# Context attention on one core: rounded parts and mask sums on ScalarE, remainders and a row added to x on VectorE, taken from GpSimd

## What was changed

GpSimd keeps the reciprocal roots of the layer norm, the paddings and the tables. ScalarE now makes the rounded parts of the plain context after the first tile of a batch, those of the dense weights after tiles 9 and 14, and the sums over the mask after every tile. VectorE makes the remainders: half of the plain context's after the first tile of a batch and half in the middle of the next, those of the dense weights after tiles 9 and 14; it adds the row b2 to X after tiles 10 and 13. The mask is summed with an accumulating copy instead of reduced with a minimum, and the flag compares the sums with the lengths of the stretches. The second load of dense weights moves two batches later in the list of transfers.

```diff
--- before.py
+++ after.py
@@ -430,10 +430,12 @@
 
 
         A = {k: sem("a_" + k) for k in (
-            "w_in", "wv_in", "wp", "passed", "nat_hi", "nat_lo", "w_hi", "w_lo", "pad", "ctxT_in", "nat_in", "ctx_hi", "ctx_lo",
+            "w_in", "wv_in", "wp", "nat_hi", "nat_lo", "w_hi", "w_lo", "pad", "ctxT_in", "nat_in", "ctx_hi", "ctx_lo",
             "qp", "qp_hi", "qp_lo", "csum", "s", "own", "nb", "exp", "norm", "t", "t_out_act", "t_out_dve", "u", "ut",
             "u_hi", "u_lo", "o", "o_hi", "o_lo")}
         TG = [(0, 4), (4, 4), (8, 4), (12, 1)]
+        DENSE_AT = [2 * QT + 1, 3 * QT + 2]
+        B2_AT = [2 * QT + 2, 3 * QT + 1]
         TB = [(4, 0), (5, 0), (0, 0), (7, KD * P)]
 
         def turned_probabilities(g, w=P):
@@ -482,9 +484,9 @@
                 load_plain(b)
                 if b + 1 < B:
                     load_turned(b + 1)
+                if b == B - 1:
+                    m_sync(sp, 1)
                 load_mask(b)
-                if b == 1:
-                    m_sync(sp, 1)
 
         def q_banks(b):
 
@@ -531,8 +533,6 @@
                         w = P if t < KT - 1 else KLAST
                         last = split_matmul(pe, PS[:, 6, n % 2 * D:(n % 2 + 1) * D], [p[0:w, t, :] for p in a_pt],
                                             [c[0:w, t, :] for c in a_nat], t == 0, t == KT - 1)
-                    if n % QT == QT - 1 and g < len(TG) - 1:
-                        last.then_inc(A["passed"], 1)
                 last.then_inc(A["u"], 1)
 
             def turn_attended(n):
@@ -641,17 +641,28 @@
                     act.activation(ZT[:, b, 0, m, :], PS[:, 4 + m, :], ACT.Identity,
                                    bias=col("bv", m)).then_inc(A["o_hi"], 1)
 
+            def plain_high(b):
+                act.wait_ge(A["nat_in"], b * 32 + 32)
+                wait_past(act, A["u"], b * QT)
+                for t0, nt in TG:
+                    w = P if t0 + nt < KT else KLAST
+                    act.activation(a_nat[0][0:w, t0:t0 + nt, :], a_raw_nat[0:w, t0:t0 + nt, :], ACT.Copy
+                                   ).then_inc(A["nat_hi"], 1)
+
+            def flags(n):
+                b, i = n // QT, n % QT
+                act.wait_ge(flag_in, b * 16 + 16)
+                for at, into in ((slice(0, W0), fl_a), (slice(W0, S2), fl_b)):
+                    act.activation(fl_m[:, i, at], fl_m[:, i, at], ACT.Copy, accum_out=into[:, n:n + 1]
+                                   ).then_inc(flag_red, 1)
+
             product()
             for j in range(2):
                 ln_high(act, 0, 0, j, 6 + j)
             for k in range(KD):
                 context(0, k)
             queries_back(0)
-            act.wait_ge(A["nat_in"], 32)
-            for t0, nt in TG:
-                w = P if t0 + nt < KT else KLAST
-                act.activation(a_nat[0][0:w, t0:t0 + nt, :], a_raw_nat[0:w, t0:t0 + nt, :], ACT.Copy
-                               ).then_inc(A["nat_hi"], 1)
+            plain_high(0)
             act.wait_ge(A["wv_in"], 32)
             act.activation(a_w[0][:, 1, :, :], a_raw[:, 2, :, :], ACT.Copy).then_inc(A["w_hi"], 1)
             for n in range(NT):
@@ -684,25 +695,17 @@
                             ln_high(act, 0, b + 1, j, 2 + j)
                     if i == 2:
                         queries_back(b + 1)
+                if i == 0 and b:
+                    plain_high(b)
+                if n in DENSE_AT:
+                    dense_high(act, DENSE_AT.index(n))
+                flags(n)
             m_gelu(act, 0)
             m_gelu(act, 1)
             attended(NT - 1)
             output(B - 1)
 
         def a_pool(pool):
-            def split_plain(b):
-                pool.wait_ge(A["nat_in"], b * 32 + 32)
-                for g, (t0, nt) in enumerate(TG):
-                    at, w = slice(t0, t0 + nt), P if t0 + nt < KT else KLAST
-                    if g < len(TG) - 1:
-                        pool.wait_ge(A["passed"], (b - 1) * (len(TG) - 1) + g + 1)
-                    else:
-                        pool.wait_ge(A["u"], b * QT)
-                    pool.tensor_copy(a_nat[0][0:w, at, :], a_raw_nat[0:w, at, :]).then_inc(A["nat_hi"], 1)
-                    pool.wait_ge(A["nat_hi"], b * len(TG) + g + 1)
-                    pool.tensor_tensor(a_nat[1][0:w, at, :], a_raw_nat[0:w, at, :], a_nat[0][0:w, at, :].bitcast(F32),
-                                       ALU.subtract).then_inc(A["nat_lo"], 1)
-
             ln_rstd(pool, 0, [0])
             pool.memset(a_c[0][:, :, S2:S2P].bitcast(F32), 0.0).then_inc(A["pad"], 1)
             pool.memset(a_c[1][:, :, S2:S2P].bitcast(F32), 0.0).then_inc(A["pad"], 1)
@@ -712,17 +715,7 @@
                              ).then_inc(A["pad"], 1)
             ln_rstd(pool, 0, [1])
             ln_rstd(pool, 0, [2])
-            pool.wait_ge(LN["z"], 3 * QT)
-            split_all(pool, M, memM, 0, 0)
-            split_plain(1)
             ln_rstd(pool, 0, [3])
-            split_plain(2)
-            split_plain(3)
-            pool.wait_ge(A["ctx_lo"], B * KD)
-            pool.wait_ge(A["csum"], B * (QT + 1))
-            for g in range(GR):
-                pool.wait_ge(SP_[f"z_in{g}"], 16)
-            split_all(pool, M, memM, 1, 1)
             tables(pool)
 
         def a_dve(dve):
@@ -776,10 +769,10 @@
                 dve.wait_ge(x_in[b], 16)
                 ln_moments(dve, 0, [b])
 
-            def plain_low(g):
+            def plain_low(b, g):
                 t0, nt = TG[g]
                 w = P if t0 + nt < KT else KLAST
-                dve.wait_ge(A["nat_hi"], g + 1)
+                dve.wait_ge(A["nat_hi"], b * len(TG) + g + 1)
                 dve.tensor_tensor(a_nat[1][0:w, t0:t0 + nt, :], a_raw_nat[0:w, t0:t0 + nt, :],
                                   a_nat[0][0:w, t0:t0 + nt, :].bitcast(F32), ALU.subtract).then_inc(A["nat_lo"], 1)
 
@@ -813,8 +806,11 @@
                 dve.wait_ge(A["own"], 4 * n + 2)
                 dve.tensor_tensor(a_nb[:, i:i + 1], a_nm[:, i:i + 1], cs, ALU.add).then_inc(A["nb"], 1)
                 if n == 0:
-                    plain_low(2)
-                    plain_low(3)
+                    plain_low(0, 2)
+                    plain_low(0, 3)
+                if i == 1 and b:
+                    plain_low(b, 2)
+                    plain_low(b, 3)
                 if i == QT - 1 and b + 1 < B:
                     for k in range(KD):
                         context(b + 1, k)
@@ -850,9 +846,17 @@
                     dve.wait_ge(A["w_hi"], 2)
                     dve.tensor_tensor(a_w[1][:, 1, :, :], a_raw[:, 2, :, :], a_w[0][:, 1, :, :].bitcast(F32),
                                       ALU.subtract).then_inc(A["w_lo"], 1)
-                dve.wait_ge(flag_in, b * 16 + 16)
-                dve.tensor_reduce(fl_a[:, n:n + 1], fl_m[:, i, 0:W0], AX.X, ALU.min).then_inc(flag_red, 1)
-                dve.tensor_reduce(fl_b[:, n:n + 1], fl_m[:, i, W0:S2], AX.X, ALU.min).then_inc(flag_red, 1)
+                if i == 0 and b:
+                    plain_low(b, 0)
+                    plain_low(b, 1)
+                if n in DENSE_AT:
+                    dense_low(dve, DENSE_AT.index(n))
+                if n in B2_AT:
+                    dve.wait_ge(A["wv_in"], 32)
+                    for bb in range(2 * B2_AT.index(n), 2 * B2_AT.index(n) + 2):
+                        dve.wait_ge(LN["z"], (bb + 1) * QT)
+                        dve.tensor_tensor(X[:, bb * QT:(bb + 1) * QT, :], X[:, bb * QT:(bb + 1) * QT, :],
+                                          row("b2").unsqueeze(1).to_broadcast([P, QT, D]), ALU.add).then_inc(bias_added, 1)
                 if b + 2 < B:
                     if i == 1:
                         moments(b + 2)
@@ -872,8 +876,11 @@
             dve.tensor_reduce(fl_s[:, 0:1], fl_a[:, :], AX.X, ALU.min).then_inc(flag_sum, 1)
             dve.tensor_reduce(fl_s[:, 1:2], fl_b[:, :], AX.X, ALU.max).then_inc(flag_sum, 1)
             dve.wait_ge(flag_sum, 2)
+            dve.tensor_scalar(fl_s[:, 0:1], fl_s[:, 0:1], float(W0), None, ALU.is_ge).then_inc(flag_sum, 1)
+            dve.tensor_scalar(fl_s[:, 1:2], fl_s[:, 1:2], float(WIN), None, ALU.is_ge).then_inc(flag_sum, 1)
+            dve.wait_ge(flag_sum, 4)
             dve.tensor_tensor(fl_a[:, 0:1], fl_s[:, 1:2], fl_s[:, 0:1], ALU.subtract).then_inc(flag_sum, 1)
-            dve.wait_ge(flag_sum, 3)
+            dve.wait_ge(flag_sum, 5)
             dve.tensor_scalar(fl_b[:, 0:1], fl_a[:, 0:1], 1.0, None, ALU.add).then_inc(flag_sum, 1)
             dve.memset(fl_b[:, 1:2], 1.0).then_inc(flag_sum, 1)
 
@@ -907,17 +914,23 @@
                                   mem["w2"][wpar][0][:, :, :].bitcast(F32), ALU.subtract).then_inc(F["w_lo"], 1)
             return split
 
-        def split_all(pool, F, mem, g, wpar):
-
-            pool.wait_ge(F["w_in"], g * 32 + 32)
-            pool.tensor_copy(mem["w1"][wpar][0][:, :, :], mem["w1r"][:, :, :]).then_inc(F["w1_hi"], 1)
```

(41 more changed lines are left out.)

## The computation

```python
def _L0_xattn_ref(_q, _kv, W_kv, b_kv, W_q, b_q, W1, b1, W2, b2):
    kv = _kv @ W_kv + b_kv
    k, v = jnp.split(kv, 2, axis=-1)
    q = _q @ W_q + b_q
    scores = jnp.einsum('bqh,bkh->bqk', q, k)
    attn = jax.nn.softmax(scores, axis=-1)
    out = jnp.einsum('bqk,bkh->bqh', attn, v)
    hidden = jax.nn.gelu(out @ W1 + b1, approximate=False)
    return hidden @ W2 + b2

x = x + _L0_xattn_ref(_layernorm(x), ctx_1024, ...)      # ctx_1024: (4, 1601, 256)
x = x + _L0_ffn_ref(_layernorm(x), ...)
x = x + _L1_xattn_ref(_layernorm(x), ctx_1024, ctx_1024, mask, ...)  # mask: (4, 512, 1601), bool
x = x + _L1_ffn_ref(_layernorm(x), ...)
```

## Baseline

| | us |
|---|---|
| time, median of 3 runs | 1571.25 (1570.93 to 1572.02) |
| the profiled execution, its own time | 1566.54 |
| span of its trace | 1564.8 |
| PE (TensorE matmul) busy | 1473.0, 94% of the span |
| DVE (VectorE) busy | 1053.5, 67% |
| ACT (ScalarE) busy | 723.3, 46% |
| POOL (GpSimd) busy | 353.0, 23% |
| PE busy in the first 360 us | 309.4 |
| PE's share of the chain of waits that ended last | 58% |

### One profiled run, no edit

How to read it: one execution, slowest core, us unless ns; L and a number is a source line. 1 busy time by engine, 2 the same in 40 slices (tenths; PEclk the granted TensorE clock), 3 DMA queues, 4 the chain that set the end, 5 groups by cost and what they waited for, 6 DMA issues and landing times.

```text
span 1564.8 us, 25456 instructions
## 1 busy us (share of the span) xinstructions
PE 1473.0 (94%) x8970; PEld 1162.3 (74%) x8970; DVE 1053.5 (67%) x2482; ACT 723.3 (46%) x1552; POOL 353.0 (23%) x367
## 2 busy tenths in 40 slices
PE   6699979997999988999999999998999999999998
PEld 6688968885566655666666666665889999999997
DVE  6877774564657767766667676775667667676654
ACT  3334424333655465566666666675353222222221
POOL 0232071234154325000000000010323323232321
PEclk9999989998999999999999999999999999999999
DMA  9331100412455110100000000000105655455231
GB/s 350 105 133 64 43 22 0 162 68 85 148 171 148 49 48 28 35 12 1 15 18 21 12 1 28 1 1 25 35 1 122 139 130 111 132 111 134 81 105 58
DMA packets 78182, 115.58 MB, mean 74 GB/s; under 512 B 7447, under 2 KB 51813, under 8 KB 77797
## 3 DMA queue, kind: packets, MB, share of 16 engines
q1 hardware_dynamic: 74981, 105.50, 23.6%
q0 software_dynamic: 3072, 8.39, 1.7%
HBM read 95.00 MB, written 18.87 MB: 73 GB/s over the span
## 4 chain that ended last, share of the span: by engine, by line
PE 58%; DVE 3%; ACT 2%; issue 2%; DVEq 0%; ACTq 0%
PE PS L67 12%; PE PS L68 12%; PE PS L69 12%; PE PS L2580 7%; PE PS L2592 6%; PE PS L2568 5%; PE PS L2607 3%; ACT c_pr L2676 1%; DVE c_sm L2785 1%; DVE c_c L2760 0%; PE PS L1889 0%; DVE c_pr L2794 0%; DVE X L1119 0%; DVE c_u L2798 0%; ACT c_pt L2685 0%
## 5 line engine op out<-in xcount | busy, mean ns | idle before, releaser
L1962 ACT ACTIVATE d_hf<-PS,C 128x512 f32<-128x512 f32 x160 | 109.1, 690 | 266.2 <-PE PS L69 266.1
L2685 ACT ACTIVATE c_pt<-PS 100x512 f32<-100x512 f32 x256 | 138.8, 595 | 141.2 <-PE PS L2580 140.9
L932 POOL CAST d_h<-d_hf 128x512 fp32r<-128x512 f32 x160 | 128.1, 812 | 309.2 <-DVE d_hf L2044 251.7
L67 PE MATMUL PS<-d_w,d_h 128*128 128x256 f32 x640 | 183.3, 286 | 1.4 <-issue 1.4
L68 PE MATMUL PS<-d_w,d_h 128*128 128x256 f32 x640 | 181.1, 283 | 0.0
L69 PE MATMUL PS<-d_w,d_h 128*128 128x256 f32 x640 | 181.1, 283 | 0.0
L2676 ACT ACTIVATE c_pr<-c_sm,c_mn 128x400 f32<-128x400 f32 x256 | 158.4, 626 | 28.1 <-DVE c_mn L2785 28.1
L2785 DVE CUSTOM_DVE_ANT_0 c_sm<-PS,c_mw 128x400 f32<-128x400 f32 x256 | 136.1, 569 | 26.0 <-PE PS L2568 21.0
L347 POOL TENSOR_TENSOR rs<-ve,halfneg 128x4 f32<-128x4 f32 x12 | 12.5, 1041 | 577.2 <-DVE ve L342 541.3
L937 DVE TENSOR_TENSOR d_h<-d_hf,d_h 128x512 fp32r<-128x512 f32 x160 | 131.8, 880 | 13.6 <-POOL d_h L932 13.6
L2580 PE MATMUL PS<-ident,c_pr 128*100 128x128 f32 x1024 | 138.3, 278 | 0.0
(11 more groups left out here) (310 smaller groups left out, 3236.7 us busy)
## 6 DMA issues: line engine op xcount, KB each, us to landing
d_wb<-wscratch SPq DMA_DIRECT2D x64, 512.0 KB, 7.4
a_cT<-ctxT SPq DMA_DIRECT2D x4, 1601.0 KB, 7.5
a_raw_nat<-ctx SPq DMA_DIRECT2D x4, 1536.0 KB
zs<-e_zero SPq DMA_DIRECT2D x2, 2944.0 KB, 22.7
ys<-e_y SPq DMA_DIRECT2D x46, 128.0 KB, 1.7
e_z<-zs SPq DMA_DIRECT2D x10, 512.0 KB, 4.1
d_w1r<-l_w SPq DMA_DIRECT2D x10, 512.0 KB, 3.7
d_w2r<-l_w SPq DMA_DIRECT2D x10, 512.0 KB, 5.0
```

The costliest lines, as they stand in the source:

```text
L67: pe.matmul(out, w[0], x[0], start=first, stop=False)
L932: i = eng.tensor_copy(mem["h"][b % 2][0][:, m, :], mem["hf"][:, m, :])
L1962: act.activation(memD["hf"][:, m, :], PS[:, m, :], ACT.Silu, bias=C[:, b1 + g * 4 + m:b1 + g * 4 + m + 1]).then_inc(DM["act"], 1)
L2685: act.activation(c_pt[u % 2][0:KW, h, :, i * P:(i + 1) * P], PS[0:KW, BT + h, :].rearrange("p (t q) -> p t q", q=P), ACT.Copy).then_inc(F[ ...
```

## Expected

TensorE was taken to bound the first attention, though partly idle behind VectorE's queue; about 8 us from stalls, 4 from mask reductions and 4 from spared low clock made 16 us, so 1555 us, range 1542 to 1568 us.

## On the chip

The edit saved 1.8% of the run time.

The changed kernel took 1542.24 us (median of 4 runs, 1541.98 to 1542.80) against 1571.09 us (median of 4, 1569.57 to 1572.02), a ratio of 0.9823 with a 95% interval of 0.9810 to 0.9835: 28.9 us less. The profiled execution took 1542.80 us, its span is 1541.0 us. The two profiled executions differ by only 23.7 us, as that of before (1566.54 us) was 4.6 us under its median.

The account below looks back on a forecast made before the run.

Parts of the forecast that it names:

- The stalls: VectorE's one-column additions of bias and row sum, held up by GpSimd's long instructions: 6.8 and 8.2 us, 15 us in all.
- about 8 come back as TensorE time: Of the 15 us that VectorE's one-column additions stall, about 8 us were to return as TensorE time.
- The mask: VectorE's mask reductions, just ahead of the next tile's maximum: taking them out gives about 4 us, in the first tiles.
- the moved remainders: VectorE gets some 19 pieces of about 1.22 us, 23 us, placed where TensorE has other work.
- The clock: TensorE in the first attention: fewer gaps spare some low granted clock, about 4 us.
- ScalarE's queue: ScalarE's new mask work and copies, estimated at 48 us in all, fit into its 96.5 us of waiting for the biases.
- the way to a slower kernel: ScalarE's new work stands ahead of the next exponential; half of 48 us delays exponentials: 1580 us; slower by over 0.2%: 0.07.

## Looking back

### Why the gain was nearly twice the predicted one

The prediction was 1555 us, 16 us less than before; measured were 1542.24 us, 28.9 us less (ratio 0.9823, interval 0.9810 to 0.9835). The time lies at the very edge of the range given, 1542 to 1568 us. The way in which the gain comes about was foreseen in the main, one stall aside; the terms of the sum were too small.

**The main cause.** GpSimd's elementwise runs held up short instructions of VectorE that stand on the way to the exponential and the turned probabilities, and TensorE ran dry and then at a lower granted clock (10.3 us idle at 0.83 in 200 to 240 us, against 2.7 us at 1.00 in the changed kernel). With nothing but two one-column additions of the kernel before rewritten from a two-tensor form to a tensor with a column, and all work left where it was, the kernel took 1557.85 us against 1570.23 us, 12.4 us less (ratio 0.9922, interval 0.9904 to 0.9940). With the mask's sums moved to ScalarE as well it took 1548.71 us (about 9 us more of gain), and with GpSimd's first split of dense weights started after VectorE's sums over Z (the normalised x) 1544.07 us (4.6 us more, by ratios whose intervals just overlap). So, added in that order, 17 us of the gain is the end of stalls and about 9 us is the mask; the mask's sums moved alone gave 6.2 us. The last kernel still has all of GpSimd's work on GpSimd, and its ratio, 0.9843 (0.9826 to 0.9859), stands 0.2% from the changed kernel's: what is left for the lighter load itself is about 3 us, which the intervals don't settle.

**The stalls: right in kind, too small in size.** This is the step that failed. The prediction took the averages of the two additions (588 and 672 ns), found 15 us of stall, and let "about 8 come back as TensorE time". In the trace before nearly all of it is two waits, 6.29 and 7.19 us, in one turn of the loop, both on the path: the step between the biases of tiles 13 and 14 was 27.10 us before and 13.73 us after. With the additions alone rewritten it was 13.96 us, so in this step the waits came back whole and not by half, and the kernel gained 12.4 us. That figure holds what the clock gave there too: it stands against the 8 us and a part of the 4 us that the prediction gave to the clock. An average over 16 instructions hid that two of them waited, and that nothing could run beside them: the second stands right ahead of the remainders for which TensorE waits.

**A stall that the prediction didn't name.** VectorE's sums over Z averaged 642 ns before and 425 ns after, the four-column addition behind them 718 and 230 ns, 5.4 us of busy time in all. They met GpSimd's first split of dense weights at tile 2, where the step took 20.71 us before and 13.64 us after. Starting that split later, with the additions rewritten and the mask's sums moved, was worth 4.6 us and cut this step from 19.1 to 13.7 us.

**The mask: too small in size.** The prediction gave 4 us to the reductions taken from ahead of the maximum. Moving them alone gave 6.2 us, and about 9 us once the additions were rewritten; putting them back alone into the changed kernel cost 15.2 us. The prediction priced the moved remainders as free, as TensorE has other work there. That holds only with the reductions gone: together they fill VectorE's list ahead of the next maximum.

**The clock: right in direction, its size only in part measured.** The prediction gave 4 us to spared low clock. In 40 to 80 us the granted clock rose from 0.89 to 0.96 and in 200 to 240 us from 0.83 to 1.00, and over the span from 0.982 to 0.988. The 13 turns of the probabilities took 3.04 us in tile 3, 2.44 us in tile 7 and 3.00 us in tile 13 before, and 1.64, 1.64 and 1.58 us after, 3.6 us less in these turns alone; those of tile 1 stayed slow (2.99 and 2.82 us). How many us of the kernel's time the clock gave apart from the gaps was not measured by itself. With the row's additions put back on GpSimd one wait of 9.04 us made the kernel 13.3 us slower, at a granted clock of 0.83 in that stretch.

**ScalarE's queue: right.** Its new 34 us of mask sums and its copies went into its wait for the bias, which fell from 96.5 to 44.0 us. With only the mask's sums moved the kernel got faster, so the way to a slower kernel that the prediction named, ScalarE late for the next exponential, did not come about.

Not all of the gain made in this stage reached the end in the profiled executions: the last bias came 26.3 us earlier and the span was 23.8 us shorter. The lead was still 26.2 us at the first product with the gate weights (307.6 us before, 281.4 us after) and 23.9 us at the last turn of Z (1109.7 and 1085.8 us), so the loss lies between these two; what made it stays open.

### What to carry to other kernels

When a VectorE instruction of one column averages several times its usual time, look at its longest case and at what GpSimd does in those microseconds, before moving any work. A column added in the form that takes a tensor and a column, or a GpSimd run started behind VectorE's two-tensor instructions, gave here 17 of 29 us with GpSimd's work left on GpSimd. And price moved work in the queue as it will be: reductions worth 6 us in the old order were worth 15 us once VectorE had taken over the remainders.

### What the runs showed of the hardware

A two-tensor instruction of VectorE with both tensors in SBUF waited while GpSimd ran elementwise work, however short it was: 128x1 took 6.29 and 7.19 us in the kernel before, and 9.04 us in the changed kernel with the row's additions back on GpSimd, in place of 0.16. One with an operand in PSUM didn't: the remainders of the probabilities kept their 684 ns for 512 columns on average before and after, and four of them took 2.08 us at 201.45 us in the kernel before, in the middle of GpSimd's run. The Trainium skill, page "SBUF — State Buffer", section "SBUF: two separate sides", states that the two engines share a pair of ports as an exclusive lock, taken by a VectorE instruction "in a 2-port perf mode, or with two SBUF inputs" (the latter only against a GpSimd instruction that reads SBUF) and by GpSimd's. By that rule, the trace agrees: the two-tensor form waited and its one-column rewriting took 0.21 us inside a GpSimd instruction. The section has the lock held for the whole instruction of the engine that comes first; here a wait could outlast that, over the rest of one GpSimd instruction and three more, and the measurement decides.

An addition of a tensor and a column waited as well when it had four columns (2.18 us in place of 0.23 at tile 2, with GpSimd's split of dense weights beside it) and not when it had one (0.21 us). The Trainium skill, page "VectorE: DVE Perf Modes", section "What auto-detection actually checks", says that the mode that uses both ports needs a single source and a destination in SBUF whose outermost non-unit dimensions are even or equal. That fits the four columns; that it is the reason for the difference was not tested apart.

How long the wait is was not the same each time. The three one-column additions above waited until the whole run of GpSimd had ended, over the rest of one instruction and three more. The six of tiles 4, 8 and 12 of the kernel before, which met GpSimd's split of the plain context, waited only for the end of the one instruction that they met, 0.40 or 0.41 us for the bias and 0.56 or 0.57 us for the row sum. The row sum's addition of tile 12, which ends at 200.69 us, and GpSimd beside it, whose subtraction ends at 200.68 us:

```profile
200.12 0.57 DVE L824 TENSOR_TENSOR a_lt<-a_l,a_p 128x1 f32<-128x1 f32 x1 [1.91 <-ACT a_p L668]
198.29 2.39 POOL L703 TENSOR_TENSOR a_nat<-a_raw_nat,a_nat 128x1024 fp32r<-128x1024 f32 x1
200.62 1.03 POOL L701 CAST a_nat<-a_raw_nat 128x1024 fp32r<-128x1024 f32 x1
```

The sums over Z (128x256) got in once in each GpSimd instruction (1.13, 1.14, 2.52 us), and GpSimd's instructions grew beside them, from 1.04 to 1.29 us for a copy and from 2.39 to 2.58 us for a subtraction. What decides whether VectorE gets in behind one instruction or behind the run stays open.
